# Forming expert 0's first four slots from ten token tiles, with the routing done between their parts

**Profiler page.** The page is one execution under the profiler, slowest core; times in us unless marked ns, Lnnn a source line. Parts: engine busy times, 40 slices in busy tenths (PEclk is TensorE's granted clock), DMA queues, the critical chain, the costliest instruction groups (busy, mean ns, idle before and its releaser), DMA issues.

```text
span 471.2 us, 15942 instructions
## 1 busy us (share of the span) xinstructions
PE 426.9 (91%) x5172; PEld 381.1 (81%) x5173; DVE 303.9 (64%) x758; ACT 258.7 (55%) x564; POOL 218.8 (46%) x280
## 2 busy tenths in 40 slices
PE   2668999999998989999999999998999998999990
PEld 2246787777754789999999999998999998999980
DVE  1788888888459266667667676765766767354440
ACT  1733555555540256666676776765767666454540
POOL 4866755555444204535354453543544444444331
PEclk9999999999998699999999999999999999999995
DMA  7997252100022405255336425534534611212221
GB/s 230 357 332 304 76 215 86 44 27 24 22 59 121 169 1 158 44 157 167 71 129 167 145 51 160 168 61 130 167 59 138 169 23 33 33 22 36 31 33 11
DMA packets 18029, 52.22 MB, mean 111 GB/s; under 512 B 2822, under 2 KB 11398, under 8 KB 15916
## 3 DMA queue, kind: packets, MB, share of 16 engines
q1 hardware_dynamic: 9964, 38.49, 23.4%
q0 software_dynamic: 8048, 13.51, 14.9%
HBM read 45.30 MB, written 8.91 MB: 115 GB/s over the span
## 4 chain that ended last, share of the span: by engine, by line
PE 61%; issue 2%; DVE 1%; DVEq 1%; ACT 1%; POOL 0%; ACTq 0%; POOLq 0%
PE bank L1466 39%; PE bank L1479 18%; PE bank L1447 2%; PE bank L1436 1%; PE bank L1262 1%; PE bank L1431 1%; ACT w_hi L690 1%; DVE area_h L1218 0%; DVE w_lo L1033 0%; DVEq L1033 0%; POOL out L630 0%; DVEq L310 0%; DVEq L1229 0%; ACT x_full L788 0%; ACTq L690 0%
## 5 line engine op out<-in xcount | busy, mean ns | idle before, releaser
L1466 PE MATMUL bank<-area_h,w_hi 128*128 128x128 f16 x2240 | 193.4, 220 | 6.7 <-issue 3.5
L1466 PEld LDWEIGHTS bank<-area_h,w_hi 128*128 128x128 f16 x2240 | 149.4, 98 | 11.3 <-issue 7.4
L1466 PE MATMUL bank<-area_h,w_lo 128*128 128x128 f16 x1120 | 154.8, 220 | 0.0
L1218 DVE SCALAR_TENSOR_TENSOR area_h<-bank,area_h 128x256 f32<-128x256 f32 x140 | 59.4, 425 | 93.0 <-PE bank L1466 73.4
L1479 PE MATMUL bank<-w_hi,area_h 128*128 128x256 f16 x560 | 97.4, 273 | 0.0
L576 POOL DMA_INDIRECT rows_of<-c_rows,idx_next x33 | 33.5, 1014 | 121.1 <-PE bank L1447 121.1
L1466 PEld LDWEIGHTS bank<-area_h,w_lo 128*128 128x128 f16 x1120 | 86.5, 98 | 0.0
L798 ACT ACTIVATE area_h<-bank 128x256 f32<-128x256 f32 x140 | 53.5, 382 | 54.3 <-PE bank L1466 40.6
L1479 PE MATMUL bank<-w_lo,area_h 128*128 128x256 f16 x280 | 76.4, 273 | 0.0
L803 ACT ACTIVATE area_h<-area_h 128x256 f16<-128x256 f32 x140 | 58.1, 415 | 16.3 <-DVE area_h L1218 14.1
L613 POOL DMA_INDIRECT out<-area_n,idx_now x33 | 52.7, 1597 | 28.2 <-POOL area_n L607 28.2
(11 more groups left out here) (202 smaller groups left out, 583.5 us busy)
## 6 DMA issues: line engine op xcount, KB each, us to landing
staged<-in_moe_w SPq DMA_DIRECT2D x16, 1536.0 KB
c_rows<-w_lo SPq DMA_DIRECT2D x8, 256.0 KB, 2.2
area_h<-in_x SPq DMA_DIRECT2D x1, 1536.0 KB, 16.0
area_x<-in_x_cols SPq DMA_DIRECT2D x5, 256.0 KB, 2.6
w_hi<-in_mlp_w SPq DMA_DIRECT2D x1, 768.0 KB
w_lo<-in_int_w SPq DMA_DIRECT2D x1, 768.0 KB, 13.1
area_x<-in_x_cols SPq DMA_DIRECT2D x1, 768.0 KB, 14.9
w_hi<-in_id_rows SPq DMA_DIRECT2D x1, 576.0 KB, 18.3
```

The costliest lines, as they stand in the source:

```text
L1218: v.scalar_tensor_tensor(hidden[:, q, :], ps_up[q], H_SCALE / W_SCALE, silu_g[:, q, :], ALU.mult, ALU.mult).then_inc(hidden_done, 1)
L1466: last = mm(ps[:, f * P:(f + 1) * P], part[:, col:col + P], x_t[:, xp * KC + k, :], start=(i == 0), stop=(i == 3 * KC - 1))
```

**Starting point.**

| What | Value |
|---|---|
| median of three runs | 470.54 us |
| the profiled execution, its time | 472.97 us |
| the profiled execution, its span | 471.2 us |
| mean granted TensorE clock | 0.975 of full speed |
| busy share: PE, DVE, ACT, POOL | 91%, 64%, 55%, 46% |
| matmuls of the gate and up layers (L1466) | 3360, 96 to a slot: 35 slots |

**Task.**

```python
c = _mlp_ln(cat, int_W1, int_b1, int_W2, int_b2, int_g, int_be)      # per token, 256 wide
logits = jnp.einsum('bth,eh->bte', c, router_w) + router_b
topv, topi = jax.lax.top_k(logits, TOP_K)                            # 2 of 8
gates = jax.nn.softmax(topv, axis=-1)
def body(acc, inputs):
    e, gw, uw, dw = inputs
    w = jnp.sum(gates * (topi == e), axis=-1)
    h = silu(einsum('bth,fh->btf', c, gw)) * einsum('bth,fh->btf', c, uw)   # F = 1024
    return (acc + einsum('btf,hf->bth', h, dw) * w[..., None], None)
return x + out
```

**Modification.** The tokens of the first ten tiles (groups 0 to 4) that chose expert 0 get their places early, while the last group is in the pipeline, and fill four slots; places left empty there stay empty, and expert 0's later tokens start behind place 512. Rows of slots 0 and 1 are gathered inside the last group, those of slots 2 and 3 behind it. The last group's end (flip, logits, ranking) and the routing of all tokens are cut into parts that stand between the parts of slots 0 to 3. The results of these four slots are kept ungated in the ring and scaled once the gates are known. The dummy matmuls of the routing stage go. `exp` of the gate's difference is a power on GpSimd instead of an activation. Weight pieces: four are split during slots 0 to 3.

```diff
+EARLY = 4
+ET = 10
+EG = ET // GT
-NSLOT = TOPK * T // P + E - 1
+NSLOT = TOPK * T // P + E - 1 + EARLY
...
+            def early_places():
+
+                run, place_e, tiles = early_f[:, 0], early_f[:, 1], early_f[:, 2]
+                dve.wait_ge(early_counted, 1)
+                link(v.tensor_copy(tiles, ps_early_tiles))
...
+                link(v.tensor_copy(early_place[:], early_i[:, 1:3]))
+                dve.wait_ge(iota_spread, 2)
+                dve.wait_ge(in_lo_ready, NG * 2)
+                dve.wait_ge(in_hi_ready, NG)
+                link(v.tensor_tensor(early_row[:, 0], iota_rep[:, 0:EARLY, 0:ET],
+                                     early_place[:, 0:1, :].to_broadcast([P, EARLY, ET]), ALU.is_equal))
...
+                v.tensor_tensor(early_col, iota_rep[:, :, 0:ET], early_place[:, 1:2, :].to_broadcast([P, P, ET]),
+                                ALU.is_equal).then_inc(early_rows_ready, 1)
...
# GpSimd, in the last group
+                if isinstance(g, int) and g == NG - 1:
+                    pool.wait_ge(early_index_ready, 1)
+                    pool.wait_ge(c_stored, 16 * EG)
+                    gather_early(range(0, 2))
...
# TensorE, first_layer: the second hidden block of the last group waits for the early slots
+                    elif n == 1 and not has(g + 1):
+                        early_slots()
...
+            def early_slots():
+                pe.wait_ge(early_rows_ready, 2)
+                for a in range(ET):
+                    last = mm(ps_early_token, early_col[:, :, a], early_row[:, 1, :, a], start=(a == 0), stop=(a == ET - 1))
+                last.then_inc(early_found, 1)
...
             groups(pe, group)
-            keep_warm(13)
-            flip_c(NG - 1)
-            keep_warm(4)
-            route_logits(NG - 1)
-            keep_warm(8)
...
# TensorE, gate_up: what stands between the quarters of the first four slots
                 for q in range(NQ):
-                    if q == NQ - 1:
+                    if early == 0 and q == 1:
+                        flip_c(NG - 1)
+                    if early == 0 and q == 2:
+                        route_logits(NG - 1)
+                    if early == EARLY - 1 and q == 1:
+                        slot_tokens()
+                    if q == NQ - 1 and early != EARLY - 1:
                         flip_rows(s + 1)
...
             flip_rows(0)
             keep_warm(3)
-            slot(0, 0, first=True)
+            pe.wait_ge(lo_split, NPC)
+            for s in range(EARLY):
+                slot(s, 0)
+            flip_rows(EARLY)
+            slot_gates()
...
# VectorE, the places of expert 0's later tokens
+                link(v.tensor_scalar(expert_pad[:], tile_run[:, 0, ET - 1:ET], -1.0, float(EARLY * P), ALU.mult, ALU.add))
+                link(v.tensor_scalar(expert_pad[:], expert_pad[:], 0.0, None, ALU.max))
+                link(v.tensor_scalar(tile_run[:, 0, ET:NT], tile_run[:, 0, ET:NT], expert_pad[:, 0:1], None, ALU.add))
...
# VectorE, slots 2 and 3
+            slot_rows()
+            split_low(NPC)
+            split_low(NPC + 1)
+            product(2, 0, False)
+            product(2, 1, False)
+            low_part(2, 0)
+            slot_columns(0)
+            product(2, 2, False)
+            low_part(2, 1)
+            slot_experts()
+            product(2, 3, False)
+            low_part(2, 2)
+            low_part(2, 3)
+            rows_out(3)
+            slot_columns(1)
+            split_low(NPC + 2)
+            split_low(NPC + 3)
+            product(3, 0, False)
+            slot_pieces()
+            product(3, 1, False)
+            gather_index()
+            low_part(3, 0)
+            gate_rows()
+            product(3, 2, False)
...
# ScalarE
+            def taken(s):
+
+                act.wait_ge(y_done, s + 1)
+                act.activation(y_ring[:, s], ps_y, ACT.Copy).then_inc(y_taken, 1)
...
+            for s in range(EARLY):
+                act.activation(y_ring[:, s], y_ring[:, s], ACT.Copy, scale=slot_gate[:, s:s + 1]).then_inc(y_ready, 1)
```

More of the change, by code:

```diff
@@ L17 @@
+import math
 import numpy as np
@@ L501, in back_low, with gather_early @@
                     .then_inc(c_lo_ready, 1)
+            def gather_early(slots):
+                for s in slots:
+                    pool.indirect_dma_start(rows_of[:, s, :], None, c_dram[0:ET * P, :],
+                                            bass.IndirectOffsetOnAxis(ap=early_gather[:, s:s + 1], axis=0))\
+                        .then_inc(first_gather[s], 16)
             def group(g):
@@ L579, in gather_after @@
[L579 to L592, removed]
@@ L593, in _, with gather_slot @@
-            for s in range(3):
-                pool.wait_ge(first_gather[s], 16)
-                pool.sem_inc(slot_x_ready, 1)
+            pool.sem_inc(ring_free, RING)
+            pool.sem_inc(slot_x_ready, EARLY)
+            def gather_slot(s):
+                pool.tensor_copy(idx_next[:], gather_i[:, ds(s, 1)]).then_inc(next_copied, 1)
+                pool.wait_ge(next_copied, s - (EARLY - 1))
+                pool.wait_ge(xt_done, s)
+                pool.sem_inc(pool_held, 1)
+                pool.indirect_dma_start(rows_of[:, 0, :], None, c_dram,
+                                        bass.IndirectOffsetOnAxis(ap=idx_next[:], axis=0)).then_inc(next_gather, 16)
@@ L617, in _ @@
             pool.tensor_copy(idx_end[:], scatter_i[:, ds(ahead, 2)]).then_inc(end_copied, 1)
-            gather_after(0)
+            gather_slot(EARLY + 1)
             scatter(0, first=True)
-            gathered(0)
-            with pool.Fori(1, ahead) as s:
-                gather_after(s)
+            gathered(EARLY + 1)
+            scatter(1)
+            gather_slot(EARLY + 2)
+            scatter(2)
+            gathered(EARLY + 2)
+            scatter(3)
+            with pool.Fori(EARLY, ahead) as s:
+                gather_slot(s + 3)
                 scatter(s)
-                gathered(s)
+                gathered(s + 3)
             for i in range(2):
@@ L754, in group @@
                 else:
-                    spread_iota(0)
+                    spread_iota(1)
                 if not opening:
@@ L763, in group @@
                     norm_h(g + 2)
+                if isinstance(g, int) and g == NG - 2:
+                    spread_iota(0)
                 if not has(g + 1):
-                    spread_iota(1)
                     split_high(g)
@@ L789, in rows_full, with hidden_parts @@
                                    scale=cols[:, 8 + k:9 + k]).then_inc(x_full_done, 1)
-            def hidden_parts(s, first=False):
+            def hidden_parts(s):
+                first = isinstance(s, int) and s == 0
                 for q in range(NQ + 1):
-                    if q == NQ - 1:
+                    if q == NQ - 1 and not (isinstance(s, int) and s == EARLY - 1):
                         rows_full(s + 1)
@@ L798, in hidden_parts @@
                         act.activation(silu_g[:, q, :], ps_gate[q], ACT.Silu, scale=1.0 / W_SCALE).then_inc(silu_done, 1)
+                    if first and q == 0:
+                        flip_c(NG - 1)
                     if q == 1 and not first:
@@ L1072, in _, with link, early_choice @@
             dve.sem_inc(topk_step, 6)
+            steps = 0
+            def link(ins):
+                nonlocal steps
+                steps += 1
+                ins.then_inc(route, 1)
+                dve.wait_ge(route, steps)
+            def early_choice():
+                dve.wait_ge(topk_step, EG * 6 + 6)
+                link(v.tensor_scalar(early_is[:], pick[:, 0:ET, :], 0.0, None, ALU.is_equal))
+                v.tensor_tensor(early_chosen[:], early_is[:, :, 0], early_is[:, :, 1], ALU.add).then_inc(early_ready, 1)
@@ L1074, in group, with early_index @@
+            def early_index():
+                dve.wait_ge(early_found, 1)
+                v.tensor_scalar(early_gather[:], ps_early_token, -1.0, 0.0, ALU.add, ALU.max).then_inc(early_index_ready, 1)
             def group(g):
@@ L1084, in group @@
                     gained(g + 1, 2)
+                if not has(g + 1):
+                    early_places()
                 if has(g - 1):
@@ L1088, in group @@
                     pathway(g + 2, g - 2)
-                elif has(g - 2):
+                elif has(g - 2) and g < NG - 1:
+                    rank(g - 2)
+                    early_choice()
+                else:
+                    early_index()
                     rank(g - 2)
@@ L1132, in _ @@
[L1132 to L1141, removed]
@@ L1148, in _ @@
[L1148 to L1152, removed]
-            link(v.tensor_tensor(place[:], place[:], slots_e[:, 2, None, :].to_broadcast([P, NT, E]), ALU.add))
@@ new lines, in _, with tile_places @@
+            expert, most, least = slot_f[:, 1], slot_f[:, 2, 0:NS], slot_f[:, 3, 0:NS]
+            per_slot, empty, token = (slot_f[:, i, 0:NS] for i in range(4, 7))
```

(131 more changed lines are left out.)

218 lines of the change are left out of this document (108 added, 110 removed).

**Predicted.** TensorE was taken to bound the kernel after routing, at 8.24 us a slot; 23 + 3.3 - 8 - 6 - 2 gave about 10 us, taken as 8 for a possible extra slot: 462.5 us, range 454 to 472 us.

**Effect.** Run time went up by 1.2%.

The kernel became slower: 477.71 us (median of four runs, 474.43 to 478.56) against 470.78 us, a ratio of 1.0117 with a 95% interval of 1.0077 to 1.0157. A ratio here compares executions in the fast state alone and is not the quotient of the two medians, which like the ranges are of all executions. The profiled execution took 477.75 us with a span of 475.6 us, against 472.97 and 471.2 us. In the two traces, 10.0 us of gain are there when slot 4 starts, and gone when slot 7 does.

What follows compares the result with a forecast made beforehand.

Steps and rivals of the forecast that it cites:

- Slot 0's start: Between last group and first expert slot: 30.1 us of routing; starting on rows gathered during the last group gains 23 us.
- The last group itself: Last group before slot 0: 3 us longer, because its first layer now waits for the early places.
- The routing's matmuls: Routing work staying on TensorE: matmuls 2.86 us, at most 4.92 us; with flips, logits and counts about 8 us given back.
- VectorE's waits: Slots 2 and 3: 6 us of waits added, as column comparisons and other routing share VectorE with the slots' products.
- 3.3 us that come back: First four slots: the 3.3 us they now lose against four times 8.24 us were to be regained.
- The column comparisons: Routing work on VectorE, put at 4.76 us, sharing that engine with the slots' products.
- The exposed gather of slot 4: Before slot 4: its gather is exposed for about 2 us, counted as given back.
- the sum itself: All terms together, 23 + 3.3 - 8 - 6 - 2: about 10 us gained, 8 us taken as likeliest.
- The strongest way to the other side: Expert 0's slots: padding adds one of 8.24 us, one third of a chance; with VectorE's waits doubled, 475 us.
- the slower side: Whole kernel: slower by over 1%, given a chance of 0.17.
- The waits of VectorE at twice the figure: VectorE's waits at twice the forecast 6 us; together with a slot added by padding, the kernel takes 475 us.

**Why the prediction was wrong.**

The measured time was 477.7 us, outside the range of 454 to 472 us, and slower where faster was forecast.

**The main cause.** What the early slots won was given back behind them, at waits for GpSimd's queue and for the weight pieces and at half clock beside these waits, and the prediction had no term for any of it behind slot 3. Slot 4 started 10.0 us ahead of the kernel before. Then the changed kernel lost 5.8 us in slot 4, 4.9 us in slot 6 and 3.9 us in a stretch near 400 us. GpSimd's part is shown by a pair of kernels. With four weight pieces split in an idle stretch the kernel took 481.13 us, TensorE waiting 6.27 us for slot 7's rows. With nothing further changed than the order on GpSimd (slot 7's gather ahead of slot 3's scatter, its signal ahead of slot 4's) it took 471.85 us, against 471.59 us of the kernel before in the same comparison; the ratios, 1.0162 (interval 1.0093 to 1.0231) and 0.9982 (0.994 to 1.0024), stand clear of each other. In the faster of the two both the gather and the pieces are mended: the change then no longer costs 1.2%, but a gain can't be measured either.

**Slot 0's start, forecast 23 us earlier: near, one part off.** It was 21.7 us earlier on the span, 21.1 us when both traces are timed from the start of group 4's router matmuls. Slot 0 started 3.8 us behind the last group, as forecast (some 4 us). The last group itself was 5.2 us longer, not 3: TensorE waited 2.47 us for VectorE's early columns, which had waited 2.18 us for ScalarE to spread the iota, and from 128.6 us on it ran at half clock (four fp32 matmuls took 1.91 us where they took 1.03 before).

**The routing's matmuls, 8 us, VectorE's waits, 6 us, and 3.3 us that come back, in slots 0 to 3: right in sum, by luck.** The four slots took 48.0 us, 15.0 us more than four times 8.24 us; the forecast had 14 us, and 2 us for a gather. The parts were different. The routing's work on TensorE took about 10 us, half of it the gate matmuls with 5.2 us. TensorE's waits for VectorE in these slots were 1.9 us, not 6. The 3.3 us which slots 0 to 3 of the kernel before lose against four times 8.24 us were to come back, and did so only in part: slot 0 began at a granted clock of 0.50 again, for its first 48 expert matmuls (the first 24 took 2.74 us where 1.34 us is normal), some 2.4 us. The column comparisons took 2.4 us for both instead of 4.76.

**The exposed gather of slot 4, 2 us: no wait there.** The rows had landed at 181.6 us, when slot 3 ended at 182.2 us; the gate matmuls followed at once. A larger loss stood inside slot 4, which took 14.45 us: 2.91 us of wait for a product on VectorE behind two weight splits, 1.85 us for the last pieces of the next expert, and 1.1 us more with a granted clock of 0.50 from 186.6 to 190.0 us.

**The step that failed** is the sum itself, 23 + 3.3 - 8 - 6 - 2, "about 10 us": it stops at slot 4. Up to there it came out within a microsecond, its errors cancelling (10.0 us on the span, 9.4 us from group 4's router matmuls). It put what lies behind at nothing, as if slot 4 and all later ones ran as in the kernel before, while the change had moved work into that region. The runs showed 14.6 us there in place of nothing:

- The results of four slots are kept until the gates are known, so four scatters become ready together. Each took 3.8 to 6.5 us from issue to landing and waits for the landing of the one before; with the gathers between them GpSimd got through one in 5.4 to 8.0 us. The gather of slot 7, later in the same program order, was issued at 214.6 us, and TensorE waited 3.02 us for it. Issued at 207.5 us, in the kernel with that order alone changed, it left slot 6 at 8.24 us instead of 13.12; its run times, 472.5 to 481.4 us, are too spread to show the 3.5 us of its trace. The difference shows in the pair named above, where the later gather also ran beside a weight load.
- Four weight pieces instead of eight are split in the first four slots, and the pace of two a slot catches up only at an expert's start, where TensorE waits. With three pieces in slots 8 and 9 the wait near 400 us was 1.92 us instead of 3.65. The kernel before, deprived of two pieces in slot 8, became 0.54% slower (interval 0.21 to 0.88%).
- The clock fell beside these waits, and some 4.6 of the 14.6 us went with it, an estimate from the slots' lengths (1.1 us in slot 4, 1.9 in slot 6, 1.6 near 400 us). Near 400 us a slot took 9.84 us instead of 8.21 in four of the six kernels traced that have the change, and 8.21 in the other two. What decides between the two was not found.

**The strongest way to the other side was the wrong one.** It was an extra slot through padding, as an even spread leaves at most 400 of expert 0's tokens in the first ten tiles. There was none; 3360 gate and up matmuls ran, as before, and TensorE's wait for the next expert's pieces, in front of slot 5, says that expert 0 again took five slots. As its later tokens fit one slot of 128, at least 385 of its tokens, 513 or more in all, stood in the first ten tiles: the spread was not even. The time fell on the slower side, which had been given a chance of 0.17, for another reason. The waits of VectorE at twice the figure did not come either; they were 1.9 us.

The Trainium skill, in "DMA: Bandwidth & Descriptors", section "Rules for kernel authors", has an accumulating DMA wait for the semaphore of an earlier access of the same bytes. The kernel waits in this way between any two scatters, and the trace shows the price: the second scatter's index is copied at 196.25 us, when the first, issued at 192.27 us, has landed. The first four slots hold different tokens of one expert, so no two of their scatters add to the same token's row, only to the spare rows that empty places point to. Whether these four need the wait was not tried. The Trainium skill, in "DMA: Bandwidth & Descriptors", section "Anatomy of one DMA — SWDGE (gpsimd) path", fits 2.0 us plus the bytes over 436 GB/s, by which a scatter of 128 rows of 1 KB is estimated at 2.3 us; the trace has 3.8 to 3.9 us in quiet moments, and the measurement decides.

**What to carry to other kernels.**

When work is started early and its results can only leave later, count the backlog at the moment they can leave: here it stood in GpSimd's program order, and what came after it was late. Put the transfers that feed the bottleneck ahead of those that only drain results, and the signals that announce them too. And when a change takes a background task's steps out of a stretch (here the weight pieces), look for the place where that task's pace is the limit, however far behind.

**What the runs showed of the hardware.**

- A scatter of 128 rows landed 3.8 to 3.9 us after its issue in quiet moments, but 6.5 us (issued at 203.3 us) in the changed kernel, where a weight load had been issued 1.3 us ahead of it and the core's transfers ran at 231 GB/s from 202 to 210 us. In the kernel with pieces 12 to 15 split earlier it took 8.7 us beside a weight load of 1.5 MB issued 1.7 us behind it, and the gather of slot 7's rows took 5.8 us beside the same load, where it took 2.8 us in the changed kernel. Work done earlier can pull a load onto such transfers.
- The two column comparisons on VectorE took 2.38 us each while GpSimd was busy for 3.45 us with an operation of 1280 elements a partition, and 1.22 us each where GpSimd did nothing and the iota lay in another buffer. Which of the two made the difference was not tried. The Trainium skill, in "GPSIMD Engine Reference", section "Specifications", says that GpSimd shares its interfaces to SBUF with VectorE, which collides with VectorE operations of two SBUF inputs; that agrees with the rows and doesn't settle it.
- TensorE's granted clock was 0.87 in slot 6, and after its 3.0 us wait 24 matmuls took 2.56 us instead of 1.34: the engine was at 1.2 GHz and not at 2.4. After shorter waits it was not always so: behind a wait of 1.92 us near 400 us one kernel ran at the full clock (4.19 us for 72 matmuls), and another fell to half for a part of them (5.82 us).
- The clock also fell where TensorE had no wait. In the changed kernel it was busy with the gate matmuls for all of 182.4 to 186.6 us at a granted clock of 1.00, and for all of 186.6 to 190.0 us, the end of these matmuls and slot 4's first, at 0.50.
- The changed kernels' times are more spread than those of the kernel before: 472.5 to 481.4 us for one of them in four runs, against 468.1 to 474.2 us in nineteen. The clock beside the waits can be a reason; it wasn't shown.
